# Order of VectorE's work and of the query and key jobs in a cross-attention kernel

### What is the reference?

```python
q = (layernorm(x) @ W_q).reshape(b, 512, HEADS, 64)
k = (context @ W_k).reshape(b, 1601, HEADS, 64)     # context: 4 x 1601 x 192
v = (context @ W_v).reshape(b, 1601, HEADS, 64)
sim = einsum('bihd,bjhd->bhij', q, k) * 64 ** -0.5
sim = where(mask, sim, -max)                         # layer 0 alone
attn = softmax(sim, axis=-1)
x = x + einsum('bhij,bjhd->bihd', attn, v).reshape(b, 512, HEADS * 64) @ W_o + b_o
```

### What was edited?

The key chunk 0 of the next group comes before its query in the job order of all engines. On VectorE, the maxima of a tile (positions 0 to 3) now all come first, then the end of the maxima, then every job, then the inversions and the scaling. In layer 1 the four inversions move from tiles 4, 5, 6, 7 to two each in tiles 5 and 7.

```diff
             if g + 1 < G:
-                jobs += {0: [("q", g + 1, 0), ("k", g + 1, 0)], 1: [("k", g + 1, 1)], 2: [("k", g + 1, 2)],
+                jobs += {0: [("k", g + 1, 0), ("q", g + 1, 0)], 1: [("k", g + 1, 1)], 2: [("k", g + 1, 2)],
                          3: [("k", g + 1, 3)]}.get(t, [])
...
+                    parts_at = {4 + i: (i,) for i in range(NT)} if masked else {5: (0, 1), 7: (2, 3)}
...
                     for g in range(G):
                         for t in range(KT + 1):
-                            for x in maxima_at(g, t, 0, 1):
-                                maximum(*x)
-                            for x in at(g, t):
-                                if x[0] != "out":
-                                    job(x)
-                            if g >= 1 and 4 <= t < 4 + NT:
-                                invert(g - 1, t - 4)
-                            if g >= 1 and t in (8, 9):
-                                normalise(g - 1, t - 8)
-                            for x in maxima_at(g, t, 2, 3):
+                            for x in maxima_at(g, t, 0, 1, 2, 3):
                                 maximum(*x)
                             if t == max(where)[0] and g + 1 < G:
                                 maxima_end(g + 1)
                             for x in at(g, t):
-                                if x[0] == "out":
-                                    job(x)
+                                job(x)
+                            if g >= 1:
+                                for i in parts_at.get(t, ()):
+                                    invert(g - 1, i)
+                                if t in (8, 9):
+                                    normalise(g - 1, t - 8)
```

### What did one profiled run look like?

One profiled execution on the slowest core, in us unless ns is written; L12 is line 12 of the kernel. 1 busy time (PEld: TensorE's weight loads), 2 busy tenths in 40 slices (PEclk: granted clock), 3 DMA queues, 4 the chain that ended last, 5 costly groups with the idle time before them and its releaser, 6 DMA issues. The chain is left out here.

```text
span 3323.7 us, 38334 instructions
## 1 busy us (share of the span) xinstructions
PE 2858.5 (86%) x12634; PEld 1755.0 (53%) x12634; DVE 1907.9 (57%) x3786; ACT 1302.1 (39%) x2299; POOL 1670.5 (50%) x1408
## 2 busy tenths in 40 slices
PE   6578885999999999685699989999999999999979
PEld 5333333556565555443455556555555556555457
DVE  2456675666766665434555555555655655565546
ACT  1144452445454454120244444444444444444410
POOL 0344202566656667400266666666666666666720
PEclk8778898999999999795799999999999999999979
DMA  8766503232331321100322232312322232222110
GB/s 277 146 161 155 127 1 93 63 96 53 95 75 47 95 60 30 32 0 0 94 64 64 58 91 64 72 47 66 94 64 55 65 98 53 62 64 67 30 51 26
DMA packets 113533, 245.81 MB, mean 74 GB/s; under 512 B 15366, under 2 KB 61703, under 8 KB 112184
## 3 DMA queue, kind: packets, MB, share of 16 engines
q1 hardware_dynamic: 107128, 219.82, 26.4%
q0 software_dynamic: 5696, 23.42, 2.5%
q10 hardware_dynamic: 512, 0.13, 0.0%
HBM read 107.31 MB, written 31.76 MB: 42 GB/s over the span
## 5 line engine op out<-in xcount | busy, mean ns | idle before, releaser
L995 POOL TENSOR_TENSOR ACC<-ACC,PR 128x512 f32<-128x512 f32 (+1 forms) x1056 | 1338.4, 1292 | 536.8 <-ACT PR L1168 531.2
L1168 ACT ACTIVATE PR<-banks 128x512 f32<-128x512 f32 (+1 forms) x832 | 468.4, 596 | 717.5 <-PE banks L1083 704.9
L1227 DVE TENSOR_REDUCE mx<-banks 128x2 f32<-128x800 f32 (+1 forms) x512 | 505.4, 987 | 379.5 <-PE banks L1054 374.9
L1099 PE MATMUL banks<-PR,V 128*64 128x512 f32 (+1 forms) x2496 | 600.5, 605 | 0.0
L1054 PE MATMUL banks<-KH,QZ 128*128 128x400 f32 (+1 forms) x1536 | 493.1, 377 | 101.7 <-DVE mx L1227 65.1
L1082 PE MATMUL banks<-QA,KA 128*128 128x512 f32 (+1 forms) x1248 | 517.1, 414 | 8.5 <-DMA QB<-ROW 7.6
L1083 PE MATMUL banks<-QB,KB 65*128 65x512 f32 (+1 forms) x1248 | 494.7, 396 | 0.0
L1054 PEld LDWEIGHTS banks<-KH,QZ 128*128 128x128 f32 x1536 | 269.0, 190 | 308.2 <-issue 129.6
L1168 ACT ACTIVATE PR<-banks,small 128x512 f32<-128x512 f32 (+1 forms) x416 | 269.7, 686 | 304.3 <-PE banks L1083 289.5
L1224 DVE CUSTOM_DVE_ANT_0 banks<-banks,maskadd 128x400 f32<-128x400 f32 (+1 forms) x512 | 292.7, 585 | 125.7 <-PE banks L1054 120.0
L1082 PEld LDWEIGHTS banks<-QA,KA 128*128 128x128 f32 (+1 forms) x1248 | 231.1, 185 | 208.3 <-issue 177.9
(11 more groups left out here) (228 smaller groups left out, 3095.4 us busy)
## 6 DMA issues: line engine op xcount, KB each, us to landing
KA<-KH SPq DMA_DIRECT2D x192, 400.5 KB, 5.7
CX<-ctx_split SPq DMA_DIRECT2D x8, 2403.0 KB, 10.5
WK<-wk_split SPq DMA_DIRECT2D x48, 256.0 KB, 5.7
WV<-wv_split SPq DMA_DIRECT2D x24, 512.0 KB, 3.6
QA<-QZ SPq DMA_DIRECT2D x96, 128.0 KB, 2.3
QB<-QZ SPq DMA_DIRECT2D x96, 128.0 KB, 2.4
first<-in_w_in SPq DMA_DIRECT2D x8, 1024.0 KB, 6.3
second<-in_w_out1T SPq DMA_DIRECT2D x8, 1024.0 KB, 9.1
```

Of the source, the lines that this page charges most:

```text
L995: pool.tensor_tensor(acc, other, PR[0:r, n % RING, :], ALU.add).then_inc(summed, 1)
L1099: last = pe.matmul(OB[h * DH:(h + 1) * DH, :], V[0:r, g % 4, s, h * DH:(h + 1) * DH], PR[0:r, (n + h) % RING, :], start=(s == 0), stop=(s ...
L1168: act.activation(PR[0:r, n % RING, :], SB[n % 3][0:r, :], ACT.Exp, bias=keybias[0:r, g // pairs, t:t + 1] if masked else 0.0).then_inc(pro ...
L1227: dve.tensor_reduce(mx[:, :, t, c], both[:, :, 0:w], AX.X, ALU.max).then_inc(mx_done, 1)
```

### How long did it take before?

| | before |
|---|---|
| median of three runs | 3326.07 us |
| profiled execution, its own time | 3325.43 us |
| its span in the trace | 3323.7 us |
| granted TensorE clock, mean | 0.936 |
| TensorE (PE) matmul busy | 2858.5 us, 86% |
| VectorE (DVE) busy | 1907.9 us, 57% |
| GpSimd (POOL) busy | 1670.5 us, 50% |
| ScalarE (ACT) busy | 1302.1 us, 39% |

### What was predicted before the run?

The prediction took TensorE to bound both cross-attention stages, losing what it waits for in program order. Its terms: 3326 - 50 (query's bank) - 20 (maxima) + 20 (later bank waits) = 3276 us, range 3246 to 3308.

### Did it help?

New time over old: 0.9888, so faster.

The changed kernel takes 3288.8 us (median of four runs, 3283.47 to 3290.25) against 3325.5 us (median of four runs, 3316.32 to 3333.54). The ratio is 0.9888, with a 95% interval of 0.9859 to 0.9916: 36.7 us faster. The profiled execution took 3290.25 us, its span is 3288.5 us, 35.2 us shorter than the span of before, at a mean granted clock of 0.938.

A forecast was written before the change was run, and what follows sets the result against it.

The forecast's parts named there:

- both waits that fell: TensorE's key-chunk matmuls waiting for QA on VectorE, 54.1 us, and maxima waiting for the maximum before, 65.1 us.
- both that rose: Bank waits on TensorE: key chunk 3 for chunk 2's bank, 10 us; the sum job for chunk 1, 10 us.
- the exchange of the query and key chunk 0: TensorE's key chunk reusing the query's bank waits 54.1 us over 48 groups; key chunk 0 in front gives about 50 back.
- Maxima first on VectorE: TensorE's maxima wait 65.1 us for the maximum before; the new VectorE order wins 20 us of it.
- The wait between the two maxima of a tile without a job: TensorE's 0.62 us wait there is the 0.99 us reduction itself on VectorE, and stays.
- The price of that order at chunk 3: Layer 0: key chunk 3 waits for chunk 2's bank, whose subtraction now comes later; 0.6 us in 16 groups, 10 us.
- The sum job similarly waits for chunk 1: TensorE's sum job waits for chunk 1, as side work ends later in its tile; 0.3 us in 32 groups, 10 us.

### Why was the prediction right, and where a term was off?

The forecast was 3276 us, 50 us faster, with a range of 3246 to 3308 us. The measured 3288.8 us lies inside; 36.7 us were won. The forecast named both waits that fell and both that rose; one of its prices was four times too small, and that the time lies in the range all the same is owed to the range's width.

**Main cause: the exchange of the query and key chunk 0.** The forecast said that the chunk behind the query waits 54.1 us in 48 groups for the query's bank, and that the exchange gives about 50 us back. This was right. After the change no wait for the query's difference is left, and with the exchange alone the kernel took 3279.53 us against 3324.53 us, 45 us less. The bank of chunk 0 is freed by one ScalarE copy and a 1.16 us difference, which starts while TensorE still projects the query; in the group read it ends 0.6 us before chunk 1 needs the bank.

**Maxima first on VectorE: 20 us of layer 1's 65.1 us of waits were forecast as won, and 17.9 us were.** TensorE's waits for the previous maximum fell from 65.1 to 47.2 us in layer 1. In layer 0, for which the forecast counted nothing, they fell by another 7.0 us (28.8 to 21.8), so 24.9 us in all. In the group read, the maximum of tile 4 waited 1.61 us before, because VectorE did a key difference while a finished maximum lay ready, and 0.26 us after. The wait between the two maxima of a tile without a job stayed, as forecast: 0.62 us in a group read before the change and 0.62 us in one read after it. Which part of the 24.9 us is owed to the moved inversions was not tried.

**The price of that order at chunk 3 was forecast as 10 us and measured as 6.3 us.** The wait of the key chunks for a key difference rose from 5.4 to 11.7 us; what was added are 14 waits of 0.45 us in layer 0, where the forecast had put 16 of 0.6 us.

**The mis-sized term: "The sum job similarly waits for chunk 1: 0.3 us in 32 groups, 10 us".** The mechanism was right, the size was not: this wait rose by 42.5 us, from 3.6 to 46.1 us, in 44 places. Both of its factors were too small. In layer 1 the wait was about 1.0 us in 30 groups: VectorE is still busy with the query's difference when the block of the maximum and the copy of chunk 1 are ready, and then has a 0.99 us maximum and a 1.16 us difference to do in a row before the sum can start. And the wait falls in layer 0 as well, not in 32 groups alone: 14 places and 15.0 us. With the one key difference put ahead of the one maximum in tile 1, and nothing else altered in the change, this wait fell to 8.5 us and the kernel took 3250.79 us.

So the two halves do not simply add. The exchange alone gave 45 us, VectorE's order alone 7.5 us (3316.98 against 3324.53 us), together 36.7 us. The sum waited 17.7 us under VectorE's new order with the query first, and 46.1 us with the key first. With the query first TensorE stood 1.17 us before key chunk 1, and VectorE was done with the query's difference before TensorE had computed the block of scores for the next maximum. With the key first TensorE no longer stands there. In the group read after the change that block is finished at 2311.18 us, but VectorE works on the query's difference until 2311.93 us, so the maximum and the key difference behind it start late by 0.75 us. The sum waits 1.03 us there, and 0.44 us in a group read with the query first.

What is left of the sum's wait with that one difference put ahead (8.5 us) is nearly all VectorE's conversion of the mask in three groups of layer 0, 2.6 to 2.7 us each. The exchange made these longer, from 1.2 us each; the forecast has no term for them.

VectorE did its work in the order of its program: at 2311.95 us it started the maximum that came first there, although the copy for the key difference behind it had been ready since 2311.88 us and TensorE needed that difference 1.03 us sooner than it came. The Trainium skill says of the queues, in "PSUM — Partial Sum Buffer", section "Engine vs sequencer instructions": "ScalarE/VectorE/GpSimdE queues are strict FIFO." The trace agrees.

### What carries over to other kernels?

When work on an in-order helper engine is sorted by kind ("all of these first"), go through every buffer that the moved work frees, and ask which instruction of the bottleneck engine needs it next and how soon. Here the maxima were rightly first in most tiles, and one tile in which a bank was needed sooner cost 38 us. Once one wait is removed, look for the next wait on the same engine: here VectorE used to finish the query's difference while TensorE stood, and once TensorE no longer stood, that work delayed what TensorE needed next.

### What did the runs show of the hardware that was not expected?

VectorE's scaling of the outputs, 96 identical instructions of 128 x 256, took 815 ns on average before and 536 ns after. It took 814 ns with the exchange alone and 538 ns with VectorE's order (and the moved inversions) alone, so it goes with the latter; single ones took between 0.41 and 1.49 us in every kernel. In the rows of layer 1 one such instruction took 1.04 us before:

```profile
2311.19 5.17 POOL L995 TENSOR_TENSOR ACC<-ACC,PR 128x512 f32<-128x512 f32 x4 [1.17 <-ACT PR L1168]
...
2311.70 1.04 DVE L1241 TENSOR_TENSOR OT<-OT,RD 128x256 f32<-128x256 f32 x1
```

and 0.47 us after:

```profile
2291.16 5.15 POOL L995 TENSOR_TENSOR ACC<-ACC,PR 128x512 f32<-128x512 f32 x4 [1.28 <-ACT PR L1168]
...
2293.47 0.47 DVE L1241 TENSOR_TENSOR OT<-OT,RD 128x256 f32<-128x256 f32 x1
```

GpSimd was adding beside both, so its being busy does not by itself explain the longer one; the cause stays open. These 96 instructions account for 26.7 us (77.9 to 51.2 us) of the 36.4 us by which VectorE's busy time fell. TensorE's list of waits names this instruction neither before nor after, so nothing of the 36.7 us is owed to it by that list.
